# Destination tables with rows of 512 bytes, and three slots for z in the second pass, in a four-layer graph network kernel

## The diff under test

The destination table's rows get 512 bytes: 384 of data as before and 128 more, which the last subtraction fills with a second copy of the third part. Each window load brings the whole row. The matmuls read the same 384 bytes. To make room, `zs` and `act_out` of the second pass get three slots, taken by batch number modulo 3, and ScalarE waits for the logits of the batch three back.

```diff
+WINDOW_ROW = 4 * D
...
-            win = sb("win", [P, Q, B, L.parts * L.window], L.win_dt)
+            win = sb("win", [P, Q, B, WINDOW_ROW if L.parts == 3 else L.window], L.win_dt)
             z = [pb(f"z{n}", [P, 512]) for n in range(2)]
-            zs = sb("zs", [P, Q, B * L.window])
-            act_out = sb("act_out", [P, Q, B * L.window]) if soft else zs
+            ZQ = 3 if soft else Q
+            zs = sb("zs", [P, ZQ, B * L.window])
+            act_out = sb("act_out", [P, ZQ, B * L.window]) if soft else zs
...
                 if soft:
-                    wait(act, logits_ready if H > 1 else act_done, b.used(Q))
-                    act.activation(zs[:, b.q, :], z[b.q % 2][:, 0:B * L.window], ACT.Relu, scale=-1.0
+                    wait(act, logits_ready if H > 1 else act_done, b.used(ZQ))
+                    act.activation(zs[:, b.n % ZQ, :], z[b.q % 2][:, 0:B * L.window], ACT.Relu, scale=-1.0
                                    ).then_inc(below_made, 1)
...
-            self.parts = ctx.enter_context(nc.sbuf_tensor(n + "_parts", [P, 2, CHUNK, 3 * L.window], BF16))
+            self.parts = ctx.enter_context(nc.sbuf_tensor(n + "_parts", [P, 2, CHUNK, WINDOW_ROW], BF16))
...
             for part in range(2):
-                out = left if part == 0 else self.parts[:, q, 0:m0, 2 * w:3 * w]
                 dve.wait_ge(self.rounded, 2 * c + part + 1)
-                v.tensor_tensor(out, left, self.parts[:, q, 0:m0, part * w:(part + 1) * w], ALU.subtract
-                                ).then_inc(self.left, 1)
+                rounded = self.parts[:, q, 0:m0, part * w:(part + 1) * w]
+                if part == 0:
+                    v.tensor_tensor(left, left, rounded, ALU.subtract).then_inc(self.left, 1)
+                else:
+                    v.tensor_tensor(self.parts[:, q, 0:m0, 2 * w:WINDOW_ROW].rearrange("p m (t w) -> p m t w", w=w),
+                                    bc(left, 2, [P, m0, 2, w]), bc(rounded, 2, [P, m0, 2, w]), ALU.subtract
+                                    ).then_inc(self.left, 1)
...
-        Layer(0, "mlp", D, D, 32, 0, dram("mlp_src", [NP, D]), dram("mlp_dst", [NP, 3 * D], BF16)),
-        Layer(1, "gatv2", D, D, 16, HEADS, dram("gatv2_src", [NP, D]), dram("gatv2_dst", [NP, 3 * D], BF16)),
+        Layer(0, "mlp", D, D, 32, 0, dram("mlp_src", [NP, D]), dram("mlp_dst", [NP, WINDOW_ROW], BF16)),
+        Layer(1, "gatv2", D, D, 16, HEADS, dram("gatv2_src", [NP, D]), dram("gatv2_dst", [NP, WINDOW_ROW], BF16)),
```

More of the change, by code:

```diff
@@ L537, in add_gathered @@
                 made = z[b.q % 2][:, 0:B * w]
-                total = made if soft else zs[:, b.q, :]
+                total = made if soft else zs[:, b.n % ZQ, :]
                 nc.vector.tensor_tensor(total.rearrange("p (b w) -> p b w", w=w),
@@ L545, in leaky @@
                 wait(dve, below_made, b.used())
-                nc.vector.scalar_tensor_tensor(out=act_out[:, b.q, :], in0=zs[:, b.q, :], scalar=1.0 - SLOPE,
+                nc.vector.scalar_tensor_tensor(out=act_out[:, b.n % ZQ, :], in0=zs[:, b.n % ZQ, :], scalar=1.0 - SLOPE,
                                                in1=z[b.q % 2][:, 0:B * L.window], op0=ALU.mult, op1=ALU.add
@@ L564, in heads_dot @@
                 wait(dve, act_done, b.used())
-                g4 = act_out[:, b.q, :].rearrange("p (b w) -> p b w", b=B)
-                nc.vector.tensor_tensor(zs[:, b.q, :].rearrange("p (b w) -> p b w", b=B), g4,
+                g4 = act_out[:, b.n % ZQ, :].rearrange("p (b w) -> p b w", b=B)
+                nc.vector.tensor_tensor(zs[:, b.n % ZQ, :].rearrange("p (b w) -> p b w", b=B), g4,
                                         bc(att_of, 1, [P, B, D]), ALU.mult).then_inc(att_done, 1)
@@ L569, in heads_dot @@
                 nc.vector.tensor_reduce(logits[:, b.q, :],
-                                        zs[:, b.q, :].rearrange("p (r c) -> p r c", c=D // H), AX, ALU.add
+                                        zs[:, b.n % ZQ, :].rearrange("p (r c) -> p r c", c=D // H), AX, ALU.add
                                         ).then_inc(logits_ready, 1)
@@ L753, in nonlinear @@
                     wait(act, sums_made, b.used(Q))
-                    act.activation(act_out[:, b.q, :], zs[:, b.q, :], ACT.Relu).then_inc(act_done, 1)
+                    act.activation(act_out[:, b.n % ZQ, :], zs[:, b.n % ZQ, :], ACT.Relu).then_inc(act_done, 1)
             def exponentiate(b):
@@ L891, in make_sums @@
                     elif L.window:
-                        rhs = act_out[:, b.q, j * D:(j + 1) * D]
+                        rhs = act_out[:, b.n % ZQ, j * D:(j + 1) * D]
                     else:
```

## The computation

```python
x = jnp.concatenate([node_feats[src], node_feats[dst], edge_feats], axis=1)   # layer 0, "mlp"
m = jnp.maximum(x @ W1 + b1, 0.0) @ W2 + b2
return jax.ops.segment_sum(m, dst, num_segments=N_NODES)
...
xl = (x @ W_l + b_l).reshape(n, HEADS, C)                                     # layer 1, "gatv2"
xr = (x @ W_r + b_r).reshape(n, HEADS, C)
e = (edge_attr @ W_e).reshape(-1, HEADS, C)
g = jax.nn.leaky_relu(xl[src] + xr[dst] + e, NEG_SLOPE)
logits = jnp.einsum('ehc,hc->eh', g, att)
... softmax over the edges of one destination, then
msg = xl[src] * alpha[..., None]
out = jax.ops.segment_sum(msg, dst, num_segments=n).reshape(n, HEADS * C) + bias
```

## The kernel as it stood

| | before |
|---|---|
| median of 3 runs | 6137.77 us (6120.69 to 6137.93) |
| the profiled execution | 6147.47 us, its span 6145.8 us |
| busy in the span: PE, PEld, DVE | 77%, 57%, 68% |
| busy in the span: ACT, POOL | 35%, 71% |
| DMA | 1006794 packets, 902.15 MB, of which 645039 packets under 512 B |
| first edge pass, first to last gather issued | 82.3 to 2143.1 us |
| second edge pass, the same | 2271.2 to 4374.0 us |
| layers 3 and 4 | the rest, from about 4480 us |

### Profiler output for the unedited kernel

The page is one execution under the profiler, slowest core; times in us unless marked ns, Lnnn a source line. Parts: engine busy times, 40 slices in busy tenths (PEclk is TensorE's granted clock), DMA queues, the critical chain, the costliest instruction groups (busy, mean ns, idle before and its releaser), DMA issues. The chain is left out here.

```text
span 6145.8 us, 104914 instructions
## 1 busy us (share of the span) xinstructions
PE 4724.4 (77%) x32824; PEld 3508.5 (57%) x32824; DVE 4163.2 (68%) x8160; ACT 2149.0 (35%) x4790; POOL 4364.3 (71%) x4451
## 2 busy tenths in 40 slices
PE   5688877787877758888888888787537777777499
PEld 4576766676766646776676777666421111111199
DVE  4223766666665247777777777776569999999555
ACT  1112333333331122222222222221118888888611
POOL 4766777777777757777777777777727888888434
PEclk8555877667676555555555555655558898889799
DMA  6855766666666535555555555555322322222297
GB/s 172 159 140 133 212 179 184 180 177 184 179 182 161 131 84 148 146 147 148 148 146 149 148 146 147 160 146 137 85 85 82 95 90 94 89 90 67 60 368 296
DMA packets 1006794, 902.15 MB, mean 147 GB/s; under 512 B 645039, under 2 KB 932839, under 8 KB 990116
## 3 DMA queue, kind: packets, MB, share of 16 engines
q1 hardware_dynamic: 678148, 707.68, 38.6%
q0 software_dynamic: 115488, 115.45, 10.0%
q10 hardware_dynamic: 212608, 72.31, 5.0%
HBM read 656.23 MB, written 239.54 MB: 146 GB/s over the span
## 5 line engine op out<-in xcount | busy, mean ns | idle before, releaser
L493 POOL DMA_INDIRECT gatv_G<-gatv_src,src_cols x1612 | 1528.5, 948 | 607.3 <-issue 440.9
L493 POOL DMA_INDIRECT mlp_G<-mlp_src,src_cols x1612 | 1530.5, 949 | 567.2 <-issue 486.9
L2199 PE MATMUL gsoft_acc<-keys,masks 128*65 128x512 f32 (+1 forms) x1568 | 847.4, 653 | 282.2 <-POOL keys L2154 276.9
L2154 POOL TENSOR_TENSOR keys<-src_lo,gsoft_ring 128x512 f32<-128x512 f32 (+1 forms) x784 | 873.1, 1128 | 145.4 <-ACT src_lo L2255 112.7
L2199 PEld LDWEIGHTS gsoft_acc<-keys,masks 128*65 128x65 f32 x1568 | 188.5, 148 | 906.5 <-POOL keys L2154 783.8
L539 DVE TENSOR_TENSOR mlp_zs<-mlp_z,mlp_G 128x448 f32<-128x448 f32 x231 | 143.8, 623 | 808.6 <-DMA mlp_G<-mlp_src,src_cols 652.5
L895 PE MATMUL gatv_sums<-gatv_msg,gatv_same 128*128 128x68 f32 x3234 | 690.5, 403 | 0.0
L895 PEld LDWEIGHTS gatv_sums<-gatv_msg,gatv_same 128*128 128x128 f32 x3234 | 686.9, 321 | 0.1
L855 PE MATMUL mlp_z<-attr_w,mlp_attrT 128*128 128x256 f32 (+1 forms) x924 | 437.4, 570 | 296.8 <-DVE mlp_hot L512 206.4
L2251 ACT ACTIVATE src_lo<-src_lo,gsoft_flat 128x512 f32<-128x512 f32 (+1 forms) x784 | 546.9, 698 | 155.9 <-DVE src_lo L2337 155.9
L2337 DVE SCALAR_TENSOR_TENSOR src_lo<-gsoft_above,gsoft_steep,work 128x512 f32<-128x512 f32 (+1 forms) x784 | 569.3, 727 | 35.4 <-ACT src_lo L2255 27.6
(11 more groups left out here) (472 smaller groups left out, 8128.7 us busy)
## 6 DMA issues: line engine op xcount, KB each, us to landing
mean_block<-blocks SPq DMA_DIRECT2D x62, 1568.0 KB, 9.1
gsoft_ring<-blocks SPq DMA_DIRECT2D x105, 896.0 KB, 4.9
sums_gatv<-gatv_out_rows SPq DMA_DIRECT2D x231, 252.0 KB
mlp_rel<-rel_rows SPq DMA_DIRECT2D x231, 224.0 KB
sums_mlp<-mlp_out_rows SPq DMA_DIRECT2D x231, 224.0 KB
gatv_rel<-rel_rows SPq DMA_DIRECT2D x231, 224.0 KB
blocks<-masks SPq DMA_DIRECT2D x31, 1568.0 KB
blocks<-work SPq DMA_DIRECT2D x31, 1568.0 KB
```

The costliest lines, as they stand in the source:

```text
L493: pool.indirect_dma_start(out=G[:, b.gq, j * L.gathered:(j + 1) * L.gathered], out_offset=None, in_=L.gather_table, in_offset=bass.Indirec ...
L2154: nc.gpsimd.tensor_tensor(by_half(heavy[:, n % W_SLOTS, 0:w], j), by_half(weight[:, n % E_SLOTS, 0:w], j), counts_of(m, u), ALU.mult).then ...
L2199: pe.matmul(acc[j % 2][0:W, 0:width(j)], H[:, h, 0:W], heavy[:, n % W_SLOTS, 0:width(j)], start=h == 0, stop=h == KN - 1).then_inc(added, 1)
```

## Measured

Run time stayed within half a per cent, up by 0.18%.

The changed kernel takes 1.0018 times the time of the kernel before, 95% interval 1.0012 to 1.0024: 6140.63 us against 6129.82 us, medians of 42 runs each, so about 11 us (7 to 15) slower. Single runs of one kernel spread over more than that (6111.33 to 6144.94 us before, 6126.87 to 6156.74 us after), and the profiled execution of the changed kernel (6141.24 us, span 6139.5 us) happens to be shorter than that of the kernel before. The difference can therefore not be read off the two spans; what follows compares stages, and runs that magnify one part.

What follows compares the result with a forecast made beforehand. POOL's gathers were taken to bound the steady first pass and TensorE's work to cause the second pass's waits for z. From 6138 us, minus 7 for window loads, plus 7 for the doubled subtraction, gave 6138 us, range 6105 to 6160.

Steps and rivals of the forecast that it cites:

- No measurable change by the 0.3% bound, 6138 us: Whole kernel: 6138 - 7 + 7 = 6138 us, range 6105 to 6160; chance of staying within 0.3% 0.53.
- two terms of 7 us: Window loads give back 7 us at the first pass's start; the doubled subtraction in 14 chunks adds about 7 us.
- The first pass is paced by POOL's gathers, 241 in 300 us, and the padded loads don't touch it: Steady part of the first edge pass: POOL's gathers, 1.245 us each, set the pace, 8.7 us a batch, unaffected by padding.
- Giving up the fourth slot adds no wait: Second edge pass: a slot of z is read again only three batches later, so three slots add no wait.
- The doubled subtraction adds 7 us if all of it shows: Table chunks: 1024 elements take about 1.2 us against 0.69 for 512, 0.5 us more in each of 14 chunks.
- The windows' 512 bytes cost a packet the same or less, so 7 us come back at the start of the first pass: Queue 10, 23 ns per 384 bytes: if 512 cost no more, 7 us return, at most POOL's 44.3 us wait.
- The second pass is not reached by its windows: Second edge pass: POOL's 134.4 us wait for z put down to TensorE's own work at clock 0.53, not windows.
- Slower by 35 us was the strongest other way: First-pass window waits grow 28 us, all reaching POOL, plus 7 us VectorE: 6173 us; slower by over 0.3% had 0.20.

## Afterwards

### Why the prediction was nearly right in the sum and wrong in half of it

The main cause of the measured 11 us (ratio 1.0018, interval 1.0012 to 1.0024) is that the change adds two kinds of work and saves none that shows. One is the 128 more bytes of each window row: with loads of 512 bytes but the subtraction not doubled the kernel still took 1.0014 (1.0003 to 1.0024) times the time before, and with 256 bytes fewer a row than before it took 0.9971 (0.9957 to 0.9984). The other is the doubled subtraction: six times its added work, 42 us of VectorE, cost 26 us (17 to 35), and 0.62 x 6.7 us is about 4. The bytes' share, 7 us, is only what these 4 leave of the 11. It is an estimate: with the loads cut back to 384 bytes and the rest of the change in place the kernel took 1.0014 (1.0003 to 1.0024) as well, so which of the two parts is the larger is not shown.

**No measurable change by the 0.3% bound, 6138 us.** The measured 0.18% lies inside, but two terms of 7 us that were to cancel did not: one came out at about 4, the other with the opposite sign. The forecast held because both are small beside the bound (18 us), not because they cancelled. That 6138 us is within 3 us of the measured 6140.63 is luck: it stood on 6137.77 us, the median of three runs, and 42 runs put the kernel before at 6129.82.

**The first pass is paced by POOL's gathers, 241 in 300 us, and the padded loads don't touch it.** Right. The count is 241 after the change too, with the DMA engines at 0.71 instead of 0.68, and with rows of 640 bytes at 0.75. Cutting 256 bytes from each row in the first pass alone gave 1.0001 (0.9989 to 1.0012).

**Giving up the fourth slot adds no wait.** Right. Even with two slots ScalarE's idle time before it wrote one (243.0 us) ended with the sum of z and the gathered rows, which it needs anyway, and never with the logits that free the slot: VectorE makes those before it adds the next batch's rows. Three slots alone took 1.0006 (0.9994 to 1.0019).

**The doubled subtraction adds 7 us if all of it shows.** The mechanism was right, the size was taken at its bound. VectorE took 6.7 us more, and the distances between gathers grew by 3.3 us (the first gather 1.0 us later, the gap between the passes 130.4 instead of 128.1 us), or by about 4 against the mean of six traces without the doubled subtraction. Behind what the rest hides is not shown.

**The windows' 512 bytes cost a packet the same or less, so 7 us come back at the start of the first pass.** This is the step that failed. The 7 us were taken and not worked out. A packet of ScalarE's loads' queue cost 26.3 ns instead of 23.1, and the price rose with the size throughout: 12.9 ns with rows of 128 bytes, 33 ns with 640. The Trainium skill ("DMA: Bandwidth & Descriptors", Specifications) gives 512 bytes as the least transfer for line rate and says that below it a DMA engine reads, modifies and writes. On the rate these loads agree: the queue's packets moved 9.8 bytes per nanosecond with rows of 128 bytes, 14.7 to 15.8 with 384, 17.1 with 512 and 16.9 with 640 (the queue's MB over 212608 packets and their price), so the rate levels off from 512 bytes on. But a better rate is not a cheaper row: if padding is to give time back, 512 bytes must cost no more than 384, and they cost 3.2 ns more, 4.6 against the cheapest of four traces. No run here shows a read or a write added below 512 bytes. Nor did anything come back at the start: TensorE waited 79.3 us for first-pass windows instead of 83.5, POOL 42.4 us for z instead of 44.3, and traces with 384 bytes a row range from 68.5 to 83.5 and from 31.6 to 44.3.

**The second pass is not reached by its windows.** The argument was that TensorE works through 1785.6 of 2117 us at a clock of 0.53 and that POOL's wait for z comes from that. The windows themselves are indeed in time (one wait of 6.0 us for them after the change, one of 5.0 before). But cutting the rows to 128 bytes in the second pass alone gained 11 us (0.9982, interval 0.9971 to 0.9992), so the traffic of loads that are in time does reach this pass (that kernel also leaves out two of the three parts of the rows, with the same number of matmuls; the same exchange in the first pass changed nothing). The prediction looked for the loads only where somebody waits for them. By which wait the bytes act is not shown. The one profiled execution of each kernel doesn't carry a difference of 7 us: with 384 bytes a row, the second pass took 2102.8 us from first to last gather in one kernel and 2086.1 us in another (the one with three slots alone), and 2095.1 us with the change. The guess was that gathered rows land later in a busier queue, so that TensorE idles and its clock is lower for longer. VectorE's wait for gathered rows in this pass gives no clear answer (278.4 and 286.6 us with 128 bytes a row, 230.7 to 286.1 with 384, 270.1 and 295.2 with 512, 319.7 with 640). The clock's part is not borne out: over the whole kernel it was 0.682 in the mean of the 12 runs with 640 bytes and of the 11 with 128 bytes, and 0.677 in the 22 runs of the kernel before beside them.

**Slower by 35 us was the strongest other way.** It needed all window waits at the start of the first pass to grow by a third; they did not grow.

What stays open besides that wait: how the cost goes with size. 256 bytes fewer gave back 18 us (10 to 26), while 256 bytes more cost about 5 (-3 to 13) once the table stages are taken off. By the first, 128 bytes would cost 9 us, by the second 3; the change's 7 us for 128 bytes fits either, within the intervals.

### What to carry to other kernels

Padding a row to a round size moves bytes that nobody reads, and can pay by the loads' price only if a packet of the padded size costs no more than the short one; the profile's queue rows at two sizes (share x 16 x span / packets) show that before it is built in. A load for which nobody waits can still cost time by its traffic, so a cut in bytes is to be tried for each stage, not only where its own wait shows. Where a part of a change is worth a few microseconds and single runs spread over thirty, make it six times as large or cut it the other way, and read stages that hold still rather than the span.

### What the runs showed of the hardware that was not expected

The price of a packet of these loads rose with its size, at 512 bytes too; it did not fall there. Queue 10 is ScalarE's and holds the loads of three tiles in seven (SyncE's are in queue 1, among others). The price is the share of 16 engines times the span over 212608 packets, of which 177408 are window rows (693 x 2 loads of 128). The shares are given to 0.1%, so a price is good to 0.2 ns, and it mixes in the queue's other packets:

| bytes of a window row | ns a packet in queue 10 | MB in the queue |
|---|---|---|
| 128 | 12.9 | 26.89 |
| 384 (before) | 23.1 (21.7 to 23.1 in four traces) | 72.31 |
| 512 (the change) | 26.3 | 95.84 |
| 640 | 33 | 119.37 |

The pace of the second pass goes with TensorE's granted clock, and single executions differ in it. Two stretches of 400 us in the changed kernel (DVE and POOL busy us with this pass's gathered rows (instructions), granted clock, DMA share, GB/s):

```profile
2400.00:2800.00 400.00, 53.79 (x87) 286.18 (x305) 0.50 0.58 158
2800.00:3200.00 400.00, 53.31 (x88) 292.47 (x311) 0.62 0.59 166
```

At 0.50, the lower of the two levels (1.2 GHz of 2.4) throughout, POOL started 305 gathers, at 0.62 it started 311: 1.31 and 1.29 us each. Over the 1612 gathers of the pass such a step comes to some 30 us, more than the change costs. From 2300 to 4330 us POOL started 1554 instructions in the trace with the lowest clock of this pass (0.52, rows of 384 bytes) and 1572 with the highest (0.57, rows of 640 bytes), which is why the second pass can't be compared from one trace of each kernel.
